# Attention and mixture-of-experts block on eight cores: a third staging place, three loads in another order, one product in place

## What was changed

`qk_st` has three places in place of two, and ACT waits for the split three projections back. `gated` goes: the gated expert output is written over its gate row in `g_bc`, whose next load waits until the sum has been taken. In SP's program the load of query and key weights moves to the head of the iteration, the second head's spread waits until the reciprocal row of head `2 * it` has landed, and the gate row is loaded behind that spread. In POOL's program `add_bias_part` stands ahead of the split of the query and key weights.

```diff
--- before.py
+++ after.py
@@ -78,7 +78,7 @@
         w1_raw, w1_hi, w1_lo = sb("w1_raw", [P, F]), sb("w1_hi", [P, F], F32R), sb("w1_lo", [P, F], F32R)
         w2_raw, w2_hi, w2_lo = sb("w2_raw", [P, F]), sb("w2_hi", [P, F], F32R), sb("w2_lo", [P, F], F32R)
 
-        qk_st = sb("qk_st", [P, 2, 512])
+        qk_st = sb("qk_st", [P, 3, 512])
         q_hi, q_lo = sb("q_hi", [P, NQ], F32R), sb("q_lo", [P, NQ], F32R)
         k_hi = [sb(f"k_hi{i}", [P, NK], F32R) for i in range(2)]
         k_lo = sb("k_lo", [P, NK], F32R)
@@ -101,7 +101,6 @@
         h_st = sb("h_st", [P, 2, NQ])
         hid_hi, hid_lo = sb("hid_hi", [P, FB, NQ], F32R), sb("hid_lo", [P, FB, NQ], F32R)
         g_bc = sb("g_bc", [P, 2, NQ])
-        gated = sb("gated", [P, NQ])
 
         vv0 = sb("vv0", [P, KB, GH, P], F32R)
 
@@ -333,7 +332,7 @@
 
             def load_gates(e):
                 if e >= 2:
-                    sp.wait_ge(y_gated, e - 1)
+                    sp.wait_ge(acc_step, acc_no("y", e - 2))
                 sp.dma_start(g_bc[:, e % 2, :], gate_rows[e:e + 1, :].to_broadcast([P, NQ])).then_inc(ld_g[e % 2], 16)
 
             def spread(pair, h):
@@ -374,21 +373,23 @@
             spread(0, 1)
             for it in range(PAIRS):
                 nxt = it + 1 < PAIRS
+                if it + 2 < PAIRS:
+                    load_wqk(it + 2)
                 if it:
                     load_w2(it)
                 if nxt:
                     spread(it + 1, 0)
-                if it + 2 < PAIRS:
-                    load_wqk(it + 2)
                 if it:
                     load_wu(it)
-                    load_gates(it + 1)
                 if nxt:
                     load_w1(it + 1)
                 if it % 2 and it // 2 + 2 < GROUPS:
                     load_wv(it // 2 + 2)
                 if nxt:
+                    sp.wait_ge(ld_r, 16 * (2 * it + 1))
                     spread(it + 1, 1)
+                if it:
+                    load_gates(it + 1)
                 if it == 0:
                     sp.wait_ge(gT_sb, 1)
                     sp.dma_start(gate_dram, gateT[0:(NX + 1) * QB, :]).then_inc(gT_out, 16)
@@ -496,7 +497,7 @@
                 if n % 3 == 0:
                     for h in range(2):
                         pool.wait_ge(qk_in[h], spread_done(pair - 1, h))
-                src = qk_st[:, n % 2, :]
+                src = qk_st[:, n % 3, :]
                 nc.gpsimd.tensor_scalar(hi, src, 1.0, 1.0, ALU.mult, ALU.mult).then_inc(qk_hi, 1)
                 pool.wait_ge(qk_hi, n + 1)
                 nc.gpsimd.tensor_tensor(lo, src, hi.bitcast(F32), ALU.subtract).then_inc(qk_lo, 1)
@@ -550,9 +551,9 @@
                 split_w2(it)
                 if it:
                     split_head(2 * it - 1)
+                add_bias_part(it)
                 if it + 2 < PAIRS:
                     split_wqk(it + 2)
-                add_bias_part(it)
                 split_wu(it)
                 if nxt:
                     split_w1(it + 1)
@@ -604,9 +605,9 @@
 
             def stage_qk(n):
                 act.wait_ge(qk_ready, n + 1)
-                if n >= DIRECT + 2:
-                    act.wait_ge(qk_lo, n - 1)
-                nc.scalar.activation(qk_st[:, n % 2, :], ps[:, ring_bank("qk", n), :], ACT.Copy).then_inc(qk_staged, 1)
+                if n >= DIRECT + 3:
+                    act.wait_ge(qk_lo, n - 2)
+                nc.scalar.activation(qk_st[:, n % 3, :], ps[:, ring_bank("qk", n), :], ACT.Copy).then_inc(qk_staged, 1)
 
             def exponent(unit):
                 act.wait_ge(max_done, unit + 1)
@@ -809,9 +810,10 @@
                 dve.wait_ge(y_ready, e + 1)
                 dve.wait_ge(ld_g[e % 2], 16 * (e // 2 + 1))
                 dve.wait_ge(acc_step, acc_no("y", e) - 1)
-                nc.vector.tensor_tensor(gated[:, :], ps[:, O_BANK, :], g_bc[:, e % 2, :], ALU.mult).then_inc(y_gated, 1)
+                gated = g_bc[:, e % 2, :]
+                nc.vector.tensor_tensor(gated, ps[:, O_BANK, :], gated, ALU.mult).then_inc(y_gated, 1)
                 dve.wait_ge(y_gated, e + 1)
-                nc.vector.tensor_tensor(acc[:, :], acc[:, :], gated[:, :], ALU.add).then_inc(acc_step, 1)
+                nc.vector.tensor_tensor(acc[:, :], acc[:, :], gated, ALU.add).then_inc(acc_step, 1)
 
             def add_out(pair):
                 dve.wait_ge(out_ready, pair + 1)
```

## The program it belongs to

```python
def reference(x, w_q, w_k, w_v, w_u, b_u, gamma, beta, Wr, br, W1, b1, W2, b2):
    xn = _layernorm(x, axis=-1)
    return x + attn(xn) + ffn(xn)

def attn(x):
    q, k, v = ((x @ w).reshape(bs, n, 16, 64) for w in (w_q, w_k, w_v))
    dot = jnp.einsum('bqhd,bkhd->bhqk', q * scale, k * scale)
    att = jax.nn.softmax(jnp.where(causal, dot, -jnp.inf), axis=-1)
    return jnp.einsum('bhqk,bkhd->bqhd', att, v).reshape(bs, n, 1024) @ w_u + b_u

def ffn(x):
    xn = (x - mu) * jax.lax.rsqrt(var + LN_EPS) * gamma + beta
    scores, idx = jax.lax.top_k(jax.nn.softmax(xn @ Wr + br, axis=-1), 2)
    full = relu(xn @ W1_e + b1_e) @ W2_e + b2_e, for each expert e
    c = jnp.einsum('ef,efh->eh', jax.nn.relu(b1), W2) + b2
    return x + jnp.sum(scores[..., None] * (sel_full - c[idx] + c.sum(axis=0)), axis=2)
```

## Baseline

| | us |
|---|---|
| median of 3 runs | 239.61 (239.17 to 243.43) |
| the profiled execution's own time | 238.23 |
| span of its slowest core (core 2) | 236.4 |
| spans of the other cores | 229.5 to 236.1 |
| PE busy | 217.9 (92%) |
| DVE busy | 183.4 (78%) |
| POOL busy | 174.1 (74%) |
| ACT busy | 171.1 (72%) |

### One profiled run, no edit

One profiled execution on the slowest core, in us unless ns is written; L12 is line 12 of the kernel. 1 busy time (PEld: TensorE's weight loads), 2 busy tenths in 40 slices (PEclk: granted clock), 3 DMA queues, 4 the chain that ended last, 5 costly groups with the idle time before them and its releaser, 6 DMA issues.

```text
span 236.4 us, 4114 instructions; the slowest of 8 cores (229.5 to 236.4 us)
## 1 busy us (share of the span) xinstructions
PE 217.9 (92%) x1250; PEld 183.1 (77%) x1250; DVE 183.4 (78%) x390; ACT 171.1 (72%) x361; POOL 174.1 (74%) x235
## 2 busy tenths in 40 slices
PE   7899889999989999999979998999899985999983
PEld 6587769877768877888668878888788965888882
DVE  2888899779857778698857978798849976598954
ACT  2587999669944997678945997688858894399621
POOL 8567829998688969898689959996899676427400
PEclk9999999999999999999999999999999999799998
DMA  5385099347792287717892289419861798020211
GB/s 138 89 199 116 5 186 229 57 132 142 150 209 56 64 179 161 179 44 158 90 262 49 80 193 225 86 47 195 192 149 44 144 218 173 20 73 9 83 44 44
DMA packets 17397, 29.05 MB, mean 123 GB/s; under 512 B 2300, under 2 KB 7136, under 8 KB 17376
## 3 DMA queue, kind: packets, MB, share of 16 engines
q1 hardware_dynamic: 14944, 24.57, 47.4%
q10 hardware_dynamic: 2432, 4.23, 7.0%
HBM read 14.32 MB, written 0.31 MB: 62 GB/s over the span
## 4 chain that ended last, share of the span: by engine, by line
PE 45%; ACT 14%; POOL 10%; issue 10%; DVE 7%; DMA 6%; SPq 4%; ACTq 1%; DVEq 0%; POOLq 0%
PE ps L1035 12%; PE ps L1002 7%; PE ps L1015 6%; PE ps L956 5%; DMA k_c<-k_hi 4%; PE ps L958 4%; PE ps L957 4%; ACT pT_hi L626 4%; ACT prb L615 4%; ACT h_st L591 3%; SPq L350 2%; POOL k_lo L502 2%; DVE pT_lo L793 2%; ACT hid_hi L597 2%; PE ps L1045 1%
## 5 line engine op out<-in xcount | busy, mean ns | idle before, releaser
L782 DVE CUSTOM_DVE_ANT_0 prb<-ps,mask 128x1024 f32<-128x1024 f32 (+1 forms) x64 | 52.2, 817 | 14.5 <-PE ps L1002 14.0
L615 ACT ACTIVATE prb<-prb,nmax 128x1024 f32<-128x1024 f32 (+1 forms) x64 | 53.0, 828 | 13.8 <-DVE nmax L782 12.9
L793 DVE TENSOR_TENSOR pT_lo<-ps,pT_hi 128x256 fp32r<-128x256 f32 (+1 forms) x96 | 54.3, 592 | 11.0 <-ACT pT_hi L626 10.1
L626 ACT ACTIVATE pT_hi<-ps 128x256 fp32r<-128x256 f32 (+1 forms) x96 | 47.8, 515 | 19.5 <-PE ps L1015 19.1
L1015 PE MATMUL ps<-ident,prb 128*128 128x128 f32 x320 | 48.1, 274 | 1.8 <-DVE vv L774 1.1
L1015 PEld LDWEIGHTS ps<-ident,prb 128*128 128x128 f32 x320 | 38.0, 141 | 9.1 <-DVE vv L774 1.7
L1035 PE MATMUL ps<-pT_hi,vv 128*128 128x256 f32 (+2 forms) x120 | 37.5, 329 | 0.0
L1035 PE MATMUL ps<-pT_lo,vv 128*128 128x256 f32 (+2 forms) x120 | 36.3, 324 | 0.0
L1002 PE MATMUL ps<-k_hi,q_zd 128*128 128x256 f32 (+1 forms) x96 | 29.7, 364 | 1.0 <-DVE nmax L782 0.5
L768 DVE SCALAR_TENSOR_TENSOR hid_lo<-h_st,rb,hid_hi 128x512 fp32r<-128x512 f32 x32 | 29.5, 928 | 0.0
L1002 PE MATMUL ps<-k_c,q_zd 128*128 128x256 f32 (+1 forms) x96 | 29.0, 356 | 0.0
(11 more groups left out here) (149 smaller groups left out, 484.9 us busy)
## 6 DMA issues: line engine op xcount, KB each, us to landing
w_raw<-w SPq DMA_DIRECT2D x16, 256.0 KB, 6.7
q_zd<-q_hi SPq DMA_DIRECT2D x15, 256.0 KB, 3.5
k_c<-k_lo SPq DMA_DIRECT2D x15, 256.0 KB, 3.9
k_c<-k_hi SPq DMA_DIRECT2D x15, 256.0 KB, 4.6
r_bc<-recip_rows ACTq DMA_DIRECT2D x15, 256.0 KB, 4.2
g_bc<-gate_rows SPq DMA_DIRECT2D x9, 256.0 KB, 5.4
q_zd<-q_lo SPq DMA_DIRECT2D x16, 128.0 KB, 3.5
wqk_raw<-w_qk SPq DMA_DIRECT2D x8, 128.0 KB, 4.1
```

Of the source, the lines that this page charges most:

```text
L615: nc.scalar.activation(v, v, ACT.Exp, bias=nmax[:, m], scale=-1.0, accum_out=rsum[:, head % 4, slot:slot + 1]).then_inc(exp_done, 1)
L626: nc.scalar.activation(pT_view(pT_hi[head % 2], unit, c), chunk_view(unit, c), ACT.Copy).then_inc(t_hi, 1)
L782: nc.vector.tensor_tensor_reduce(prb[slot_of(unit)][:, :], score_view(unit), mask[:, NK - n:NK], 1.0, MASKED, ALU.add, ALU.min, nmax[:, m] ...
L793: nc.vector.tensor_tensor(pT_view(pT_lo[head % 2], unit, c), chunk_view(unit, c), pT_view(pT_hi[head % 2], unit, c).bitcast(F32), ALU.subt ...
```

## A guess before measuring

TensorE was taken as the bound, busy 25.27 us of a 27.0 us iteration. The terms gave 239.6 - 4 - 0.5 + 0.5 = 235.6, set at 236.0 us because some freed time meets the next wait; range 233.3 to 239.4.

## On the chip

Faster: a run takes 3.1% less time than it did.

| | before | changed |
|---|---|---|
| median (range), us | 241.51 (239.17 to 249.85), 6 runs | 233.08 (232.16 to 233.61), 6 runs |
| ratio, with 95% interval | | 0.969 (0.9635 to 0.9745) |
| the profiled execution's own time | 238.23 | 232.66 |
| span of its slowest core | 236.4 (core 2) | 230.9 (core 6) |
| spans of all cores | 229.5 to 236.4 | 227.5 to 230.9 |

The changed kernel is 3.1% faster; 233.08 us lies 0.2 us under the lower end of the forecast range. Some executions are slower than the others of the same kernel, a few of them with one die at a lower granted clock; every ratio here leaves them out, while the medians and ranges include them. In the profiled executions the shortest span fell by 2.0 us and the longest by 5.5 us: the cores are more alike now, and the slowest of them sets the time.

What follows compares the result with a forecast made beforehand.

Steps and rivals of the forecast that it cites:

- The late row: Reciprocal row ahead of `head_norm`: issued at 113.4 us, took 9.2 us to land; `head_norm` stood still 12.4 us in six places.
- the wait ahead of the second spreads: Second head's spreads put behind the landed reciprocal row: about 4 us of TensorE's 4.9 us wait before the expert's second product won.
- Off the path: GpSimd's waits for query and key weights (10.6 us), ScalarE's for staging (9.6 us): nearly vanish, mostly off the path, 0.5 us gained.
- The cost of holding SyncE: Spreads start some 4 us later, with the projected keys' split and first gate rows behind them: 0.5 us lost.

## Looking back

### Why the prediction was right on the direction and wrong on the cause

**Main cause.** The gain came from the order of two loads on SyncE's queue. With the query and key weights loaded at the head of the iteration and the gate row loaded behind the second head's spread, and nothing else changed, the kernel took 231.59 us, a ratio of 0.9658 (0.96 to 0.9717), where the whole change has 0.969 (0.9635 to 0.9745). Alone, the weights gave 0.9938 (0.988 to 0.9997) and the gate row 0.985 (0.9777 to 0.9922): added up 2.1%, together 3.4%. They remove two different delays, and while one of them stands many iterations stay long: 12 of 32 middle iterations took over 25.8 us with the weights moved alone, 15 with the gate row moved alone and none with both.

**The late row was seen rightly, its cure wrongly.** The prediction read that `head_norm` waited up to 12.4 us for reciprocal rows that took up to 9.2 us to land, and credited the wait ahead of the second spreads with 4 us. That wait alone gave a ratio of 0.9974 (0.9934 to 1.0013), and the changed kernel without it took 230.77 us, with every middle iteration at 25.6 us. What had made the row late were also the transfers issued ahead of it. On every core of the kernel before, the rows of the first head of a pair took 5.3 to 10.0 us and those of the second head 3.0 to 4.3 us. In the kernel before, core 1, SyncE's and ScalarE's queues in one iteration:

```profile
107.64 0.37 SPq L311 DMA_DIRECT2D wqk_raw<-w_qk  x1
108.07 1.34 SPq L321 DMA_DIRECT2D wu_raw<-w_u  x1
109.46 0.44 SPq L337 DMA_DIRECT2D g_bc<-gate_rows  x1
109.95 0.48 SPq L326 DMA_DIRECT2D w_raw<-w  x1
110.47 0.43 SPq L316 DMA_DIRECT2D wv_raw<-w_v  x1
110.90 0.34 ACTq L651 DMA_DIRECT2D r_bc<-recip_rows  x1
111.00 0.63 SPq L350 DMA_DIRECT2D q_zd<-q_hi  x1
```

Five loads are issued in the 3.3 us ahead of the row's, which took 6.8 us to land; the change takes the first (128 KB) and the third (256 KB) out of there. The gate row's own move is enough to bring the worst row from 8.0 to 10.0 us down to 6.4 to 7.5 us, depending on the core. The weights' own move is not: with it alone the worst row took 6.9 to 12.1 us. How much delay a row may have can be read: on core 2 the row was issued at 113.4 us and DVE was free for `head_norm` at 119.8 us, so some 6.4 us cost nothing, and 9.2 us cost the 2.9 us that DVE stood still:

```profile
122.72 0.69 DVE L801 TENSOR_TENSOR o_n<-ps,r_bc 128x512 f32<-128x512 f32 x1 [2.92 <-issue]
```

The Trainium skill ("DMA: Bandwidth & Descriptors", section "Issuing engines are not separate DMA queues") says that transfers started by different engines run on the same 16 DMA engines and interleave; the trace agrees, since the row on ScalarE's queue was late behind what SyncE had issued.

**"Off the path" was wrong for GpSimd's wait for the weights.** The prediction gave the staging and the weights 0.5 us together, as PE's wait for the staging was 0.5 us on the slowest core. The chain, as far as the waits show it, was: weights late, GpSimd late, its split of the projected keys late, no free staging place, ScalarE stopped for up to 3.8 us, its copies late, PE late. On core 0 before, PE's wait for the staging was 2.0 us:

```profile
PE ps L1015 <- ACT qk_st L609: 2.0, 3, 1.1
...
POOL wqk_raw L424 <- DMA wqk_raw<-w_qk: 13.2, 5, 3.8
ACT qk_st L609 <- POOL k_lo L502: 15.3, 6, 3.8
```

With the gate row moved and the weights left late, 15 of 32 middle iterations took over 25.8 us; with the weights early too, none, and the ratio went from 0.985 to 0.9658.

**The third place.** It was rightly taken to be worth little. The changed kernel with two places took 232.86 us and ScalarE waited 1.6 us for one; the third place and the product in place, put into the kernel before without the rest, didn't make it faster (ratio 1.0123, 1.0017 to 1.0229).

**The cost of holding SyncE.** It was counted at 0.5 us. The row wait holds the first gate rows back, which SyncE issued at 44.8 us with it and at 41.8 us without, on average over the cores, and the first expert's add starts 2.3 us later (49.9 against 47.6 us), of which 1.3 us are left at the second. On one chip the kernels with and without the wait took 232.86 us (with two places) and 230.77 us (with three).

**The size.** The forecast was 3.6 us off 239.6, by reading PE's waits on one core; the measured ratio makes it 7.4 us. That the two are not farther apart is partly luck: 4 us of gain were put down to the wait, which gave nothing that can be measured, and 0.5 us to the loads and staging places together, while the two loads alone gave 3.4%. The time is that of the slowest core, and what the late row costs differs from core to core: PE's waits ahead of the second product were 4.9, 4.6, 2.8, 2.5, 1.3, 1.0, 0.7 and 0.3 us on the eight cores of the kernel before. Making every core regular brought the spans from 229.5 to 236.4 us down to 227.5 to 230.9 us.

**The clock had a part that was not counted.** Before, on core 2, PE stood still for 2.54 us at 197.9 to 200.5 us, and its granted clock was then at half for some 3 us (the timeline, and the windows, whose last three columns are granted clock, DMA share and GB/s):

```profile
200.47 0.77 PE L956 MATMUL ps<-hid_hi,w_hi 128*128 128x512 f32 x1 [2.54 <-issue]
201.03 0.63 PE L957 MATMUL ps<-hid_lo,w_hi 128*128 128x512 f32 x1
```

```profile
core 2: us, PE busy (x) PEld busy (x) DVE busy (x) ACT busy (x) POOL busy (x), PEclk, DMA share, GB/s
...
201.00:202.00 1.00, 1.00 (x4) 0.77 (x3) 0.64 (x2) 0.34 (x2) 0.83 (x3) 0.50 0.06 16
202.00:203.00 1.00, 1.00 (x4) 0.81 (x3) 0.00 (x0) 0.00 (x0) 1.00 (x1) 0.50 0.00 0
```

The matmuls of 512 columns took 0.63 us there and 0.40 us elsewhere, and that iteration was 27.0 us long where it is 23.2 us on that core in the changed kernel. Of the 3.8 us between them the stop is 2.54 us; the rest, some 1.3 us, is an estimate of what the clock cost. The Trainium skill ("TensorE: Matmul & The Clock Gate", Part 1) says that the slow clock, 1.2 GHz, is the default and that activity brings it to 2.4 GHz; the granted clock of 0.50 after the idle stretch, the lower of these two levels, agrees.

**Left open.** Why the kernel before is slower with the third place and the product in place alone: in its three shortest executions the mean granted clock over the cores was 0.986, against 0.996 in the seven shortest of the kernel before on the same chip, and whether that is the cause or comes of longer stops of PE is not shown. Open too is whether the third place and the bias part ahead of the split add anything once the loads are moved: the kernel with both loads moved and the changed kernel without the row wait have ratios of 0.9658 (0.96 to 0.9717) and 0.9613 (0.9537 to 0.969), which overlap. The bias part's place was only moved together with the weights.

### What to carry to other kernels

When a small transfer that others wait for is late, first look at what was issued in the microseconds before it and isn't needed for a long time, and issue that elsewhere; a wait that holds a whole queue back for the small one delays everything behind it too. An engine with slack is off the path only until something of a busier engine waits for its buffers: follow the wait through the staging places, and read it on all cores when the slowest one sets the time. A transfer need not be fast, only there when it is wanted. Try the parts of a change alone and together, as here two parts of 0.6% and 1.5% made 3.4%.

### What the runs showed of the hardware

A broadcast of a 2 KB row into 256 KB, issued on ScalarE's queue, took 3.0 us to land at best. With the weights' load moved alone, one took 12.1 us behind and beside SyncE's transfers, with the DMA engines' mean busy share near 0.9 and above until it landed; the 4.1 us stop of PE that went with it cost the clock as well, 0.66 of full speed over the next 4 us.
